# One kernel of attention and routed experts: sequence 14's values earlier on TensorE, one power ahead of a scatter, two weight copies on GpSimd, the last tile's first layer ahead

**Profile.** The page is one execution under the profiler, slowest core; times in us unless marked ns, Lnnn a source line. Parts: engine busy times, 40 slices in busy tenths (PEclk is TensorE's granted clock), DMA queues, the critical chain, the costliest instruction groups (busy, mean ns, idle before and its releaser), DMA issues.

```text
span 170.5 us, 5208 instructions
## 1 busy us (share of the span) xinstructions
PE 136.7 (80%) x1664; PEld 105.1 (62%) x1664; DVE 119.2 (70%) x455; ACT 95.8 (56%) x237; POOL 89.4 (52%) x154
## 2 busy tenths in 40 slices
PE   7699649899999878957987735789896599999960
PEld 2247435676768556645754413189795499999950
DVE  5578995698769999998788438985462446566620
ACT  3155133686877666644588410958870657777620
POOL 8548868346442634064357463171058556556661
PEclk9999995999999999995699985559999879999998
DMA  4899997844435466892445110221233220010100
GB/s 129 259 249 219 248 205 179 211 104 114 122 98 169 107 210 190 263 337 102 143 145 162 40 52 17 55 85 42 68 85 98 83 70 20 26 42 30 37 0 0
DMA packets 18354, 20.53 MB, mean 120 GB/s; under 512 B 3012, under 2 KB 15815, under 8 KB 18132
## 3 DMA queue, kind: packets, MB, share of 16 engines
q1 hardware_dynamic: 16144, 16.95, 37.3%
q0 software_dynamic: 1248, 2.23, 3.9%
q10 hardware_dynamic: 936, 1.02, 2.0%
HBM read 10.88 MB, written 3.35 MB: 83 GB/s over the span
## 4 chain that ended last, share of the span: by engine, by line
PE 36%; DVE 15%; issue 14%; POOL 14%; ACT 8%; DMA 6%; another core or an unknown queue 4%; POOLq 1%; DVEq 0%; ACTq 0%
POOL out L525 8%; DVE smax L784 7%; PE pair L1516 5%; PE bank L1376 5%; ACT probs L590 4%; DMA q_stack<-nmaxT 4%; PE bank L1528 3%; DMA x<-in_x 3%; PE pair L1346 3%; PE pair L1358 2%; PE bank L1391 2%; PE bank L1386 2%; PE pair L1268 2%; POOL rstd L412 1%
## 5 line engine op out<-in xcount | busy, mean ns | idle before, releaser
L784 DVE TENSOR_REDUCE smax<-pair 128x8 f32<-128x1024 f32 x32 | 38.5, 1216 | 2.9 <-PE pair L1346 2.7
L590 ACT ACTIVATE probs<-pair 128x1024 f32<-128x1024 f32 x32 | 32.1, 1013 | 7.0 <-PE pair L1358 5.1
L525 POOL DMA_INDIRECT out<-k_stack,token x23 | 23.0, 998 | 23.3 <-DVE k_stack L1230 13.3
L690 ACT ACTIVATE k_stack<-pair,q_stack 128x128 f32<-128x128 f32 x74 | 21.7, 368 | 15.7 <-PE pair L1516 10.9
L1516 PE MATMUL pair<-q_stack 128*128 128x128 f32 x184 | 26.5, 290 | 0.4 <-DVE q_stack L1213 0.4
L1516 PEld LDWEIGHTS pair<-q_stack 128*128 128x128 f32 x184 | 24.3, 206 | 0.8 <-issue 0.7
L450 POOL DMA_INDIRECT rows_dram<-routed,rowpos x16 | 15.9, 996 | 10.2 <-DVE rowpos L909 6.8
L456 POOL CAST nmax<-smax 128x16 bf16<-128x16 f32 x16 | 3.2, 203 | 31.2 <-DVE smax L784 31.2
L1376 PE MATMUL bank<-probs,vall 128*18 128x128 f32 x480 | 17.4, 287 | 0.3 <-issue 0.3
L1528 PE MATMUL bank<-wexp,k_stack 128*128 x104 | 14.2, 279 | 3.0 <-DVE k_stack L1224 3.0
L1346 PE MATMUL pair<-k_stack,q_stack 64*128 64x128 bf16 x256 | 12.9, 225 | 3.9 <-issue 2.0
(11 more groups left out here) (188 smaller groups left out, 267.8 us busy)
## 6 DMA issues: line engine op xcount, KB each, us to landing
wexp<-in_wexp SPq DMA_DIRECT2D x8, 514.0 KB
k_stack<-k_part SPq DMA_DIRECT2D x24, 128.0 KB, 3.5
q_stack<-q_part SPq DMA_DIRECT2D x24, 128.0 KB, 3.0
q_stack<-rows_dram SPq DMA_DIRECT2D x23, 72.0 KB, 1.8
x<-in_x SPq DMA_DIRECT2D x4, 256.0 KB, 8.7
ctxT<-in_ctxT SPq DMA_DIRECT2D x3, 256.0 KB, 4.4
q_stack<-in_zeros SPq DMA_DIRECT2D x6, 128.0 KB, 3.9
rows_dram<-late_pack SPq DMA_DIRECT2D x1, 576.0 KB, 6.4
```

Source lines behind the costliest of these rows:

```text
L525: pool.indirect_dma_start(io["out"], bass.IndirectOffsetOnAxis(ap=token[:, t:t + 1].bitcast(u32), axis=0), result[t], None, bounds_check=l ...
L590: A(probs[s % 2][:, t].rearrange("p h g q -> p (h g q)"), pairs[home["shifted", s, t]][:, :], ACT.Exp, scale=HD ** -0.5).then_inc(s_exp, 1)
L690: ins = A(hidT[t % R][:, c, :], bank[1 + t % 2][:, c * P:(c + 1) * P], ACT.Relu, bias=w1cur[t % R][:, HID + c:HID + c + 1])
L784: V.reduce_max(smax[q % 2][:, :, CHUNK * t:CHUNK * (t + 1)], pairs[home["score", q, t]][:, :].rearrange("p (h g k) -> p h g k", h=2, g=CHU ...
```

**Timings so far.**

| what | before |
|---|---|
| time, median of 3 runs | 174.06 us (172.09 to 175.15) |
| the profiled execution's own time | 172.36 us |
| its span | 170.5 us |
| TensorE matmul busy | 136.7 us (80%) |
| DVE busy | 119.2 us (70%) |
| ScalarE busy | 95.8 us (56%) |
| GpSimd busy | 89.4 us (52%) |
| mean granted clock of TensorE | 0.915 |

**Task.**

```python
# x: 16 sequences x 128 tokens x 128; 16 heads of 8; 8 experts, hidden 512; top 2 of 8 are scored
x = x + tanh(g_xattn) * attention(layernorm(x), ctx, ctx)      # softmax over 128 keys, then @ Wo.T + bo
x = x + tanh(g_ffn) * ffn(layernorm(x))

def ffn(x):
    scores = softmax(x @ gate_w + gate_b)
    topk_s, topk_i = top_k(scores, 2)
    wf = scores kept where chosen, else 0
    for i in range(8):
        h = relu(x * wf[:, i] @ w1[i] + b1[i])
        out = where(wf[:, i] > 0, h @ w2[i] + b2[i], out)      # the later of the two experts stays
```

**Modification.** Four places of the order of work are changed:

- TensorE: `weigh_values(14)` goes ahead of `turn_heads(13)` and `rank(2)`, and `turn_sums(14)` ahead of `weigh_values(15)`.
- GpSimd: the power of group 3 goes ahead of the scatter of sequence 11, and the copies of the first-layer weights of tiles 3 and 4 go from ScalarE to GpSimd, between the power of group 4 and the scatter of sequence 12. The semaphore for weights in place is split by engine.
- DVE: the routing of group 3 and that of group 4 are put in another order, with the five steps of `early_done` spread among them; in group 2 the bases are added earlier.
- TensorE: `up` of the last tile goes ahead of `down` of the tile two before it.

```diff
+ACT_W1 = 3
 # GpSimd
             powers2(2)
-            scatter((5, 6, 7, 8, 9, 10, 11))
+            scatter((5, 6, 7, 8, 9, 10))
             powers2(3)
+            scatter((11,))
             powers2(4)
+            pool.wait_ge(s_taba, 1)
+            pool.wait_ge(s_wexp, 16 * EXPERTS)
+            for t in range(ACT_W1, EARLY):
+                e = pool.value_load(tab[0:1, t:t + 1], min_val=0, max_val=EXPERTS - 1)
+                G.tensor_copy(w1cur[t % R], wexp[:, ds(e, 1), HC * D:WROW].rearrange("p a w -> p (a w)")).then_inc(s_w1_pool, 1)
             scatter((12, 13, 14, 15))
 # ScalarE
-            for t in range(EARLY):
+            for t in range(ACT_W1):
                 copy_w1(t)
                 if FIRST + t < GROUPS:
                     gate_exp(FIRST + t)
 # DVE, groups 3 and 4 (early_done is now done_so_far, spread_done, bound_done, still_behind, first_start)
-            scale_logits(4); find_experts(3); bias_logits(4); how_far_apart(3); sort_logits(4); shift_logits(4)
-            find_experts(4); take_lead(3); how_far_apart(4); pick_later(3); sum_scores(3); mark_choice(3)
-            take_lead(4); invert_sums(3); pick_later(4); weigh_rows(3); mark_choice(4); scale_rows(3)
-            sum_scores(4); shift_rows(3); wait(s_rank, 4); add_bases(3); invert_sums(4); keep_chosen(3)
-            weigh_rows(4); sum_places(3); scale_rows(4); round_places(3); wait(s_rank, 5)
-            add_bases(4); shift_rows(4); keep_chosen(4); sum_places(4); round_places(4)
-            early_done(); late_table()
+            find_experts(3); how_far_apart(3); done_so_far(); take_lead(3); spread_done(); pick_later(3)
+            bound_done(); mark_choice(3); scale_logits(4); sum_scores(3); bias_logits(4); invert_sums(3)
+            sort_logits(4); weigh_rows(3); shift_logits(4); find_experts(4); scale_rows(3); wait(s_rank, 4)
+            add_bases(3); how_far_apart(4); keep_chosen(3); take_lead(4); sum_places(3); pick_later(4)
+            shift_rows(3); round_places(3); mark_choice(4); sum_scores(4); still_behind(); invert_sums(4)
+            first_start(); weigh_rows(4); wait(s_rank, 5); add_bases(4); scale_rows(4); keep_chosen(4)
+            shift_rows(4); sum_places(4); round_places(4); late_table()
 # TensorE
+            pe.wait_ge(s_ot, 14)
+            weigh_values(14)
             turn_heads(13, late_heads)
             rank(2)
-            pe.wait_ge(s_ot, 14)
-            weigh_values(14)
-            weigh_values(15, late_sums)
-            pe.wait_ge(s_norm, 14)
             pe.wait_ge(s_base, 3)
             turn_sums(14)
+            weigh_values(15, late_sums)
...
-            for t in range(TILES + 2):
-                if t < TILES:
-                    turn_rows(t)
-                if 0 < t <= TILES:
-                    up(t - 1)
-                if t >= 2:
-                    down(t - 2)
+            for t in range(TILES):
+                turn_rows(t)
+                if t > 0:
+                    up(t - 1)
+                if t == TILES - 1:
+                    up(t)
+                if t >= 2:
+                    down(t - 2)
+            down(TILES - 2)
+            down(TILES - 1)
```

More of the change, by code:

```diff
@@ L205, in build @@
         s_out = sem("results_stored")
-        s_wexp, s_b2g, s_w1 = sem("expert_weights_loaded"), sem("b2_gated"), sem("w1_in_place")
+        s_wexp, s_b2g = sem("expert_weights_loaded"), sem("b2_gated")
+        s_w1, s_w1_pool, s_w1_dve = (sem(f"w1_in_place_by_{e}") for e in ("act", "pool", "dve"))
         s_z, s_tt, s_ttc, s_up, s_ra, s_rv, s_down, s_xb2, s_res = (sem(n) for n in (
@@ L980, in write_starts, with done_so_far, spread_done, bound_done @@
                 V.tensor_tensor(tab[:, TILES:TILES + EARLY], tile_at[0:1, 0:EARLY], tile_r[0:1, 0:EARLY], ALU.add).then_inc(s_taba, 1)
[L982 to L987, removed]
+            def done_so_far():
+                order.mark(V.tensor_tensor(behind[:, :], full[:, :], ends[:, :], ALU.subtract), "behind")
+            def spread_done():
+                order.need("behind")
+                order.mark(V.tensor_scalar(behind[:, :], behind[:, :], float(EARLY), 0.0, ALU.add, ALU.max), "behind")
+            def bound_done():
+                order.need("behind")
+                order.mark(V.tensor_tensor(done[:, 0:EXPERTS], behind[:, :], full[:, :], ALU.min), "done")
+            def still_behind():
+                order.need("done")
+                order.mark(V.tensor_tensor(behind[:, :], done[:, 1:EXPERTS + 1], done[:, 0:EXPERTS], ALU.subtract), "behind")
+            def first_start():
+                order.mark(V.tensor_scalar(first_at[:, :], done[:, 0:1], float(P), float(P), ALU.mult, ALU.add), "first_at")
             def late_table():
                 dve.wait_ge(s_base, GROUPS)
+                order.need("behind")
+                order.need("first_at")
                 V.tensor_tensor(limit_step[:, :], limit[:, 1:EXPERTS + 1], limit[:, 0:EXPERTS], ALU.subtract)
@@ L1126, in _ @@
             sum_scores(2)
-            invert_sums(2)
-            weigh_rows(2)
             dve.wait_ge(s_rank, 3)
             add_bases(2)
+            invert_sums(2)
+            keep_chosen(2)
+            weigh_rows(2)
+            sum_places(2)
             scale_rows(2)
-            keep_chosen(2)
-            sum_places(2)
             shift_rows(2)
+            round_places(2)
             count_rows()
-            round_places(2)
             dve.wait_ge(s_ott, 15)
@@ L1169, in _ @@
             shift_logits(3)
+            find_experts(3)
+            how_far_apart(3)
+            done_so_far()
+            take_lead(3)
+            spread_done()
+            pick_later(3)
+            bound_done()
+            mark_choice(3)
             scale_logits(4)
-            find_experts(3)
+            sum_scores(3)
             bias_logits(4)
-            how_far_apart(3)
+            invert_sums(3)
             sort_logits(4)
+            weigh_rows(3)
             shift_logits(4)
             find_experts(4)
[L1177 to L1186, removed]
             scale_rows(3)
-            sum_scores(4)
-            shift_rows(3)
             dve.wait_ge(s_rank, 4)
             add_bases(3)
+            how_far_apart(4)
+            keep_chosen(3)
+            take_lead(4)
+            sum_places(3)
+            pick_later(4)
+            shift_rows(3)
+            round_places(3)
+            mark_choice(4)
+            sum_scores(4)
+            still_behind()
             invert_sums(4)
-            keep_chosen(3)
+            first_start()
             weigh_rows(4)
-            sum_places(3)
-            scale_rows(4)
-            round_places(3)
             dve.wait_ge(s_rank, 5)
             add_bases(4, spare_ranks)
+            scale_rows(4)
+            keep_chosen(4)
             shift_rows(4)
-            keep_chosen(4)
             sum_places(4)
             round_places(4)
-            early_done()
             late_table()
@@ L1212, in copy_w1 @@
                 wait(dve, s_ra, t - R + 1)
-                V.tensor_copy(w1cur[t % R], wexp[:, ds(e, 1), HC * D:WROW].rearrange("p a w -> p (a w)")).then_inc(s_w1, 1)
+                V.tensor_copy(w1cur[t % R], wexp[:, ds(e, 1), HC * D:WROW].rearrange("p a w -> p (a w)")).then_inc(s_w1_dve, 1)
             def add_b2(t, e):
@@ L1221, in relu @@
                 dve.wait_ge(s_up, t + 1)
-                dve.wait_ge(s_w1, t + 1)
+                dve.wait_ge(s_w1_dve, t - EARLY + 1)
                 c = HC - 1
@@ L1234, in _ @@
             dve.wait_ge(s_b2g, 1)
-            dve.wait_ge(s_w1, EARLY)
+            dve.wait_ge(s_w1, ACT_W1)
+            dve.wait_ge(s_w1_pool, EARLY - ACT_W1)
             AHEAD = 2
@@ L1510, in up @@
                 pe.wait_ge(s_ttc, t + 1)
-                pe.wait_ge(s_w1, t + 1)
+                if t < ACT_W1:
+                    pe.wait_ge(s_w1, t + 1)
+                elif t < EARLY:
+                    pe.wait_ge(s_w1_pool, t - ACT_W1 + 1)
+                else:
+                    pe.wait_ge(s_w1_dve, t - EARLY + 1)
                 wait(pe, s_ra, t - 1)
```

**Outcome.** Slower: a run takes 1.5% more time than it did.

| what | before | after |
|---|---|---|
| time, median of 10 runs each | 173.38 us (170.93 to 176.34) | 174.69 us (173.54 to 181.72) |
| ratio after / before | | 1.0151 (95% interval 1.009 to 1.0211) |
| the profiled execution's own time | 172.36 us | 174.14 us |
| its span | 170.5 us | 172.1 us |
| ScalarE busy | 95.8 us | 94.5 us |

A forecast was written before the change was run, and what follows sets the result against it. Bounds: from 96 to 111 us the strand from sequence 14's values over DVE's routing to the first tile, then TensorE and GpSimd. Terms 0.6 - 0.5 + 0.6 = 0.7 us, and perhaps 0.2 us, gave 173.2 us (171.0 to 174.9).

The forecast's parts named there:

- Last tile: nothing gained: At the end: gap before the second layer closes, but tile 20's output scatter comes 0.9 us later; no net gain.
- The choice of group 4 moves behind by about 1 us: In DVE's last routing: group 4's choice comes about 1 us later, delaying the first tile; a loss of 0.5 us.
- Two copies leave ScalarE: 0.6 us gained: At the first tiles: without two weight copies of about 0.65 us each, ScalarE scales in time; 0.6 us gained.
- Sequence 14: 0.6 us gained: Before the first tile: sequence 15's values (1.07 us) leave DVE's 3.79 us wait for the transposes; 0.6 us gained.
- Scatter 11 behind the power: On GpSimd: moving this scatter costs nothing beyond making the first loads start as late as now.
- The slow first layer shortening by 0.2 us: In the slow first layer (1.73 us against 0.89 us later): a possible further gain of some 0.2 us.

**Why the prediction was wrong.**

I had forecast 173.2 us, no measurable change with a slight gain. The kernel came out 1.5% slower (1.0151, interval 1.009 to 1.0211), 174.69 us. The main causes are two of the four moves, each shown by distances in the traces. The last tile's order costs 0.98 us at the end: from the copy of the last tile's rows to the last scatter it is 7.14 us in the changed kernel and in the kernel before with that order alone, and 6.13 to 6.16 us in the five profiles without it. DVE's new order of groups 3 and 4, together with the copies on GpSimd, delays the first tile by 0.72 us: 6.78 us after the sum of sequence 15 instead of 6.06. Together 1.7 us, 1.0% of the time, inside the interval; what the times of whole runs show of each is below.

- **"Last tile: nothing gained", a term of nought, was the largest miss.** The mechanism was named (tile 20's output comes later, GpSimd spaces the scatters), but I put the delay of tile 20 at 0.9 us, the price of one first layer. It was 1.55 us: from the copy of the last tile's rows to tile 20's scatter 4.47 us instead of 2.92. The moved first layer also had to wait for its weights, which DVE copied from 161.23 to 161.66 us; it started at 161.75, with TensorE idle ahead of it. I had also read the chain's last three scatters (161.23, 162.80, 164.59 us) as the kernel's last three, but the last one started at 166.04 us. GpSimd's spacing fell from 1.79 and 1.45 us to 1.38 and 1.29, which gives back 0.57 of the 1.55 us: +0.98. Tile 22, which the move was to help, came 0.92 us later too (DVE's write 5.95 us after the copy instead of 5.03), so the end had two reasons to be late. Its first layer started only 0.33 us sooner (1.26 us after the copy instead of 1.59), and its second layer then stood behind those of tiles 20 and 21, with 0.37 and 0.32 us gaps on TensorE between them. With the weights copied sooner and the expert numbers read ahead of that first layer, the last result was ready 0.3 us sooner and the last scatter still 0.3 us later, as tile 20 was 0.3 us later. Even my own numbers (0.9 + 2 x 1.4 against 1.57 + 1.79 us) gave a loss of 0.3 us that I wrote down as nought; the rest of the 0.98 us came with the waits.
- **"The choice of group 4 moves behind by about 1 us": right, but not the whole of it.** With all copies on ScalarE the new DVE order alone marked group 3's choice 0.40 us closer behind the sum of sequence 15 (3.09 instead of 3.49 us) and group 4's 1.09 us further behind (5.07 instead of 3.98 us). In the changed kernel GpSimd's copies add 0.6 us to both, so group 4's mark is 1.7 us late. Its way to the first tile leads over ScalarE: the exponential of group 4 waited for DVE, so ScalarE scaled the first rows 5.94 us after the sum instead of 5.44. That 0.50 us stands in both profiles that have this order and the GpSimd copies. The rest of the 0.72 us is that two warming matmuls (their result is not used) behind the late mark ran at the lower clock level (0.50 of full speed); where they ran at full speed the first tile came at 6.56 us and not at 6.78. Two DVE operations that take 0.16 us each took 0.35 and 0.59 us while GpSimd copied 512 columns and four biases per partition, and were back at 0.16 us with the copies on ScalarE. The Trainium skill ("SBUF — State Buffer", Who interferes with whom) states that a VectorE instruction with two SBUF inputs contends with a GpSimd instruction that reads SBUF, and calls the port pair that the two share an exclusive lock. The trace agrees: both stretched operations have two such inputs, and they ended at 107.54 and 108.25 us, where the two GpSimd copies beside them ended at 107.53 and 108.24 us. In the run with DVE's old order and the GpSimd copies it was another operation with two such inputs that was stretched, to 0.56 us instead of 0.17.
- **"Two copies leave ScalarE: 0.6 us gained" failed.** ScalarE did lose two copies, but between its second and third stands the exponential of group 4, and that waited 1.48 us for DVE's new order. The third copy came at 110.19 us and the first tile's rows were scaled at 110.72 us, not sooner than the 110.21 us of before. The relief was used up in that wait. With DVE's old order and the GpSimd copies ScalarE did scale the first rows 0.36 us sooner (5.08 us after the sum of sequence 15 instead of 5.44), but the first tile came at 6.02 us, against 6.06 before: the warming matmuls stood behind group 4's mark, which the GpSimd copies made 0.95 us late. I had added a gain on ScalarE and a loss on DVE, though the first tile waits for whichever comes last. With DVE's new order and no GpSimd copies it was 7.26 us.
- **"Sequence 14: 0.6 us gained" did not come.** The sum of sequence 15 started at 104.77 us before and 104.78 after. The engines went on at about 95.8 us in both, after a standstill of ScalarE of 1.8 us. What I moved out of DVE's wait (3.79 us before) was a 1.07 us piece. I had also taken that wait to be for the transposes: the profile records them at 97.87 us, 0.44 us long, 2.3 us before DVE went on at 100.57, and names no engine of this core as what ended the wait. What that was stays open. In the changed kernel sequence 14's own sum did come 0.26 us sooner (102.87 instead of 103.13 us); but group 2's ranks, now behind the values of sequence 14 and so behind the stall, were taken up by DVE at 96.67 instead of 95.90 us. Over eight profiles the stretch from sequence 15's exponential to its sum was 11.7 to 13.1 us with the new order and 11.8 to 12.5 us with the old one, so a gain or loss of 0.6 us can't be told apart from this spread.
- **Scatter 11 behind the power** was thought to leave the first loads where they were. They were issued 2.94 us after the sum of sequence 15 instead of 2.31, and nothing waited for them.
- **The slow first layer shortening by 0.2 us** did not happen: it took 1.73 us again.

What stays open: the ratio's middle is 2.6 us and the traces account for 1.7. The middle of the kernel, first tile to last, took 48.9 to 51.0 us over eight profiles, with no pattern that goes with any edit, so the rest can't be placed. No timed pair separates the two causes, as the intervals of the timed edits are 1.4 to 4.1% wide; two of the edits were executed once only. And no run takes the waits out of the last tile's order without adding another.

**What to carry to other kernels.**

- At the end of a kernel, follow the engine that issues the last outputs. Work moved forward for the last tile pushes an earlier tile's output back, and if the outputs are spaced by one engine's issue time, that earlier tile can set the end, however early the last one is.
- Before handing work to another engine, list what stands in order behind and between it on both: a relief of one engine is worth only the distance to the next wait, and here the next wait was made later by the same change.
- A copy on GpSimd is paid for by VectorE too, when VectorE's short operations with two SBUF inputs fall into its time.

**What the runs showed of the hardware.**

- Reading a number from a table in SBUF into a register costs TensorE idle time where no matmul is queued: 0.3 to 0.4 us of weight-load gap between second layers that stood back to back, gone when the reads were moved, and a 0.89 us gap ahead of the first layer when three reads were put there, though its weights lay ready 1.2 us before it started. In the steady loop no gap is seen.
- In all eight profiles ScalarE's last exponential started about 2.85 us after the one before it (2.83 to 2.93 us), though it takes 1.02 us, and in all eight a transfer of the instruction queues showed up within the microsecond before it. The Trainium skill ("Runtime: NRT & Kernel Launch", Instruction fetch mechanics) says that engines stream their instructions in blocks and that this is mostly hidden. If the stall is such a fetch, it was not hidden here; no run tested it.
- The granted clock was 0.50 of full speed, the 1.2 GHz level, from 101 to 112 us in both kernels. It had fallen sooner in the changed one (mean of 97 to 101 us: 0.60 against 0.96), although TensorE had done no less before: 2.72 us busy of the four from 93 to 97 us, against 2.27.
